# Decoder layer on one core: key and query parts reordered, attention stacks loaded in other row groups

**Profile.** The page is one execution under the profiler, slowest core; times in us unless marked ns, Lnnn a source line. Parts: engine busy times, 40 slices in busy tenths (PEclk is TensorE's granted clock), DMA queues, the critical chain, the costliest instruction groups (busy, mean ns, idle before and its releaser), DMA issues.

```text
span 880.4 us, 31487 instructions
## 1 busy us (share of the span) xinstructions
PE 676.6 (77%) x13293; PEld 555.9 (63%) x13293; DVE 465.6 (53%) x815; ACT 439.7 (50%) x667; POOL 456.8 (52%) x709
## 2 busy tenths in 40 slices
PE   2357765879778788879688877979898979887683
PEld 2345654667657677668567665868686767665462
DVE  6675353647545456547455454747575656451410
ACT  3042543646546475637455454737574746544230
POOL 7213533255646465755636564565756545644415
PEclk9677887989879799979889798979998989885655
DMA  4753555456545556654656555574757563323000
GB/s 118 98 89 60 104 153 95 139 95 152 96 104 128 108 130 126 140 114 119 96 128 121 106 112 107 139 115 126 129 154 118 133 104 96 101 62 101 10 25 12
DMA packets 86077, 93.81 MB, mean 107 GB/s; under 512 B 16034, under 2 KB 76532, under 8 KB 82868
## 3 DMA queue, kind: packets, MB, share of 16 engines
q1 hardware_dynamic: 85940, 91.81, 49.6%
HBM read 53.32 MB, written 37.40 MB: 103 GB/s over the span
## 4 chain that ended last, share of the span: by engine, by line
PE 44%; DMA 19%; POOL 10%; DVE 8%; issue 8%; SPq 7%; ACT 4%; POOLq 0%; DVEq 0%; ACTq 0%
DMA ck_stack<-ck_scr 14%; PE csums L509 6%; PE proj L302 5%; POOL xn L931 5%; DMA qk_stack<-qk_scr 4%; PE score_exp L494 4%; PE proj L324 4%; SPq L779 4%; PE score_max L368 3%; PE proj L528 3%; PE proj L537 3%; ACT cprobs L1179 2%; PE proj L468 2%; PE sums L433 2%; PE score_max L381 2%
## 5 line engine op out<-in xcount | busy, mean ns | idle before, releaser
L1455 DVE TENSOR_REDUCE cneg_max<-score_max 128x8 f32<-128x616 f32 x128 | 102.0, 797 | 123.4 <-PE score_max L478 123.1
L1179 ACT ACTIVATE cprobs<-score_exp 77x1024 f32<-77x1024 f32 x128 | 129.8, 1014 | 63.3 <-PE score_exp L494 61.7
L931 POOL TENSOR_SCALAR xn<-x,mean,root 128x128 f32<-128x128 f32 x192 | 151.3, 803 | 6.5 <-POOL root L923 6.2
L1455 DVE TENSOR_REDUCE neg_max<-score_max 128x8 f32<-128x1024 f32 (+1 forms) x96 | 117.0, 1219 | 44.2 <-PE score_max L381 27.1
L1179 ACT ACTIVATE probs<-score_exp 128x1024 f32<-128x1024 f32 x96 | 98.0, 1021 | 41.2 <-PE score_exp L399 34.0
L908 POOL TENSOR_TENSOR both<-stats 128x8 f32<-128x8 f32 x48 | 10.2, 212 | 191.1 <-DVE stats L1387 191.1
L478 PE MATMUL score_max<-ck_stack,cq_stack 51*128 51x77 bf16 x1024 | 44.0, 211 | 61.6 <-DMA ck_stack<-ck_scr 58.5
L509 PE MATMUL csums<-cprobs,cv_heads 77*32 77x128 f32 x2048 | 88.2, 303 | 2.5 <-ACT cprobs L1179 2.5
L478 PEld LDWEIGHTS score_max<-ck_stack,cq_stack 51*128 51x128 bf16 x1024 | 27.8, 102 | 76.8 <-DMA ck_stack<-ck_scr 62.6
L302 PE MATMUL proj<-ident,xn 128*128 128x128 f32 x192 | 37.7, 327 | 45.1 <-POOL xn L931 36.7
L494 PE MATMUL score_exp<-cq_stack,ck_stack 53*77 53x128 bf16 x1024 | 60.7, 242 | 11.5 <-ACT cprobs L1179 5.9
(11 more groups left out here) (142 smaller groups left out, 1435.9 us busy)
## 6 DMA issues: line engine op xcount, KB each, us to landing
qk_stack<-qk_scr SPq DMA_DIRECT2D x32, 384.0 KB
cq_stack<-cq_scr SPq DMA_DIRECT2D x64, 192.0 KB, 4.1
qk_stack<-qk_scr SPq DMA_DIRECT2D x32, 256.0 KB
ck_stack<-ck_scr SPq DMA_DIRECT2D x64, 122.7 KB
qk_scr<-q_parts SPq DMA_DIRECT2D x16, 384.0 KB, 2.8
qk_scr<-k_parts SPq DMA_DIRECT2D x16, 384.0 KB, 2.9
cq_scr<-cq_parts SPq DMA_DIRECT2D x16, 384.0 KB, 3.4
x<-in_x_dram SPq DMA_DIRECT2D x16, 256.0 KB, 3.3
```

The source lines that it names most:

```text
L931: nc.gpsimd.tensor_scalar(xn[n][:, b, :], src[:, b, :], mean[n][:, b:b + 1], root[n][:, b:b + 1], ALU.subtract, ALU.mult).then_inc(ln_out[ ...
L1179: nc.scalar.activation(dst, src, ACT.Exp).then_inc(exp_done, 1)
L1455: nc.vector.tensor_reduce(dst, src, AX_X, ALU.max, negate=True).then_inc(max_taken, 1)
```

**Starting point.**

- time, median of 3 runs: 896.49 us (888.1 to 898.86)
- span of the profiled execution: 880.4 us (no whole time is shown for that execution alone)
- busy: TensorE, VectorE, ScalarE, GpSimd: 77%, 53%, 50%, 52%
- mean granted TensorE clock: 0.842
- DMA queue of the program: 85940 packets, 91.81 MB, 49.6% of 16 engines
- chain that ended last: TensorE 44%, DMA 19%, GpSimd 10%, VectorE 8%, "issue" 8%, SP 7%, ScalarE 4%

**Computes.**

```python
x = x + self_attn(layernorm(x))               # softmax over the last 64 keys, 16 heads of 8
x = x + cross_attn(layernorm(x), ctx, mask)   # scores + mask * -100, 77 keys, biases
x = x + ffn(layernorm(x))                     # sigmoid(xr @ Wr.T) * (relu(xk @ Wk.T)**2 @ Wv.T)
```

**Modification.** The three parts are stored in the order middle, high, low (in `k_parts` and `ck_parts` it was low, middle, high, in `q_parts` and `cq_parts` high, middle, low). The six groups of 8 rows then are three runs of two parts, for queries and for keys. `load_self` makes one DMA of 16 rows for each run and side: six instead of three, keys first. Rows of `qk_scr` get 128 more columns (`PAD`), so that the eight heads of a row are eight separate pieces of 1 KB. The cross stores carry 2, 2 and 2 parts instead of 3, 2 and 1. The cross keys are loaded as 48 rows and, by two more DMAs, the 3 rows of the mask.

```diff
-RUNS_Q = ((0, 3, 0), (3, 2, 0), (5, 1, 0))
-RUNS_K = ((0, 3, 0), (3, 2, 1), (5, 1, 2))
+MID, HI, LO = range(3)
+RUNS_Q = ((0, 2, 0), (2, 2, 1), (4, 2, 0))
+RUNS_K = ((0, 2, 0), (2, 2, 0), (4, 2, 1))
...
-    qk_scr = scratch("qk_scr", [NQ, 2, 3, DH, H, NT])
+    qk_scr = scratch("qk_scr", [NQ, 2, 3, DH, H, NT + PAD])
...
             def max_upper(q, u, m):
-                pe.wait_ge(self_in[u], 48 * q + 48)
+                pe.wait_ge(self_in[u], 96 * q + 96)
...
             def cross_max(q, u, b):
-                pe.wait_ge(ck_in[u], 32 * q + 32)
+                pe.wait_ge(ck_in[u], 64 * q + 64)
...
-                sp.dma_start(qk_scr[q][1].rearrange("c d n s -> (d n) c s"), k_parts[:, :, :]).then_inc(k_stored, 16)
+                sp.dma_start(qk_scr[q][1][:, :, :, 0:NT].rearrange("c d n s -> (d n) c s"), k_parts[:, :, :]).then_inc(k_stored, 16)
...
             def load_self(q, u):
...
-                for (c, n, first_q), (_, _, first_k) in zip(RUNS_Q, RUNS_K):
-                    src = bass.AP(tensor=flat.tensor, offset=flat.offset + first_q * DH * row + u * UT,
-                                  ap=[[row, DH * n], [(3 + first_k - first_q) * DH * row, 2], [1, UT]])
-                    r = ROW0 + DH * c
-                    sp.dma_start(qk_stack[r:r + DH * n, u].rearrange("r t j i b s -> r t (j i b s)"), src)\
-                        .then_inc(self_in[u], 16)
+                for side, runs in ((1, RUNS_K), (0, RUNS_Q)):
+                    rows_of = qk_scr[q][side].rearrange("c d n s -> (c d) n s")
+                    for c, n, first in runs:
+                        r = ROW0 + DH * c
+                        sp.dma_start(qk_stack[r:r + DH * n, u, side].rearrange("r j i b s -> r (j i) (b s)"),
+                                     rows_of[DH * first:DH * first + DH * n, H // U * u:H // U * u + H // U, 0:NT])\
+                            .then_inc(self_in[u], 16)
...
-                    sp.dma_start(dst[HALF * j:HALF * j + rows, u].rearrange("r i b s -> r (i b s)"),
-                                 scr[q][:, u, j].rearrange("r i s -> r (i s)")).then_inc(landed[u], 16)
+                    sp.dma_start(dst[HALF * j:HALF * j + NROWS, u].rearrange("r i b s -> r (i b s)"),
+                                 scr[q][0:NROWS, u, j].rearrange("r i s -> r (i s)")).then_inc(landed[u], 16)
...
             def load_ck(q, u):
-                load_cross(ck_scr, ck_stack, ROWS_BIAS, ck_stored, ck_in, q, u)
+                load_cross(ck_scr, ck_stack, ck_stored, ck_in, q, u)
+                for j in range(J):
+                    r = HALF * j + NROWS
+                    sp.dma_start(ck_stack[r:r + 3, u].rearrange("r i b s -> r (i b s)"),
+                                 ck_scr[q][NROWS:ROWS_BIAS, u, j].rearrange("r i s -> r (i s)"))\
+                        .then_inc(ck_in[u], 16)
...
-                nc.gpsimd.tensor_tensor(parts[:, slot, :], rest[:, :], parts[:, 1, :], ALU.subtract).then_inc(lo, 1)
+                nc.gpsimd.tensor_tensor(parts[:, LO, :], rest[:, :], parts[:, MID, :], ALU.subtract).then_inc(lo, 1)
```

**Outcome.** Faster: a run takes 11.7% less time than it did.

The changed kernel takes **783.53 us** (median of 4 runs, 782.97 to 783.77) against 893.91 us (4 runs, 888.1 to 898.86) for the kernel before: a ratio of **0.8832, 95% interval 0.8785 to 0.8879**. The ratio is of the runs within 1.5% of the fastest of the same kernel, so it is not the quotient of the two medians. The forecast was 786. The profiled execution took 783.65 us, its span is 781.6 us, against a span of 880.4 us before: 98.8 us less.

A forecast was written before the change was run, and what follows sets the result against it. TensorE was held by waits for cross-attention keys, low clock after holes, and missing instructions. 880.4 - 53 - 30 + 7 - 6 - 29 = 769.4 us of span, plus 16.1, gives 786 us; range 750 to 850.

The forecast's parts named there:

- `xn`: TensorE's wait for GpSimd's normalized rows, 1.08 us in the step shown: stays, as a chain of fixed length.
- new wait at L368: TensorE would wait there for the self load, 0.5 us in each of 14 steps: +7 us.
- Key rows: Cross-key load as four DMAs: TensorE's wait for `ck_stack` falls from 58.5 us to 0.4 a step, -53 us.
- Clock: TensorE's stretch after each `ck_stack` wait at full clock, 2.2 us a step on average: -30 us.
- Missing instructions: TensorE's holes (30.2 us) and the low clock after them (27.5 us): half is gained, -29 us.
- Self load: Six DMAs of 16 rows in 1 KB pieces land 9.2 us after first issue instead of 11.2.
- Start: The three self loads on the chain at the start gain 2.0 us each: -6 us.
- The 16.1 us: Amount by which the median time before, 896.5 us, exceeds the profiled span; added to the forecast span.
- 1 (the self load takes over): Self load still takes 11.2 us, TensorE waits 2.3 us at L368, clock falls there: 847 us in all; chance 0.15.
- 2 (all holes go): Self load lands in 5.5 us, instructions always come in time: 738 us in all; chance 0.15.
- 3: Small pieces clog the self load, the wait at L368 grows: slower, 914 us or more; chance 0.05.
- 4: The 3-row mask DMAs land as late as the 51-row ones did: 890 us in all; chance 0.05.

The follow-up runs named there:

- e1_ck_split_alone: The kernel before with only the cross keys loaded as 48 rows and 3 mask rows, self loads as before: 826.45 us, ratio 0.9392.
- e2_self_alone: The changed kernel with the cross keys loaded as 51 rows again, the new self loads kept: 843.59 us, ratio 0.9617.
- e6_eighth_of_self: The changed kernel, but from the second quad on each self-load DMA carries only the first of its eight 1 KB pieces: 779.71 us, ratio 0.879.

**Why the prediction came out right.**

The time was right to 2.5 us, the mechanism of its largest term was right, and two errors of 12 and 14 us, in the span and in the step from span to time, cancelled: that is luck. Inside the span there is more of it: the holes and the clock came out 27.5 us worse than forecast, the waits for `ck_stack`, at L368 and for `xn` 22.1 us better. The terms, in us of span:

| term | forecast | measured |
|---|---|---|
| waits for `ck_stack` | -53 | -58.1 |
| low clock (after those waits -30, half of that after the holes -13.8) | -43.8 | -33.8 |
| holes (half of 30.2) | -15.1 | +2.4 |
| new wait at L368 | +7 | -3.3 |
| start | -6 | -1.4 |
| `xn` | 0 | -6.7 |
| rest, end of program | 0 | +2.1 |
| span | 769.4 | 781.6 |
| median of the runs over the span | +16.1 | +1.9 |

The -29 of the prediction for missing instructions stands here as its two halves, -15.1 and -13.8.

**Key rows.** Right in place, cause and nearly in size. Four DMAs in 1.61 us (forecast 1.5), no wait left, and 48 rows against 51 alone 0.70 against 2.39 us.

**Clock.** Right in kind: the stretch behind the old wait is at 1.00. The amount was too large by 10 us: the term took each low stretch as gained in full, and the stretch between the output projections still has a clock of 0.96. That the 30 shorter holes cost the rest is argued, not shown. `e1_ck_split_alone` suggests that the -30 did not belong to the key rows alone: with all `ck_stack` waits gone its TensorE is busy 556.1 us (in the longest of its four executions), only 7.1 less than before, with a clock of 0.91 beside new waits and holes.

**Missing instructions: the step that failed.** The holes are missing instructions, and the self loads' bytes make them; both were said rightly. What was wrong is that 1 KB pieces would halve them. Piece size does nothing (29.7 us with 8 KB pieces, 30.7 to 36.2 with 1 KB), and their sum did not fall. Two effects were left out that work against each other: six loads of 16 rows shrink the holes (33.8 to 10.9 in `e2_self_alone`), and a TensorE that no longer waits for keys meets the self load with the next blocks of its instructions (10.9 to 36.2 when that wait goes too; 19.8 of these 25.3 us in the blocks with a key wait and right behind them).

**Self load.** The load's length was right (7.1 us of packets for 7.5 forecast), issuing was not (3.77 us for 2.1, by one long issue). The wait at L368 did not come. In the step shown, the load landed 8.5 us after its first issue, at 336.98, where 9.2 were forecast. TensorE reached L479 2.8 us after the first issue, as forecast (419.81 - 416.98); from there to L369 it needed 7.9 us, where 6.1 were forecast, and 1.47 of the difference is the hole at 338.39. Without that hole it would have been there at 337.6, still after the landing. So it was the margin that the forecast had slightly wrong, and the holes only widen it: of the 14 such loads of half 0 from the third quad on, 11 landed early enough for a TensorE without any of its stops on the way.

**Start.** The first two of the three loads have left the chain that ended last, but the first output projection ends only 1.4 us sooner: there the chain now goes over VectorE's clearing of the stacks (L1339, L1350) and GpSimd's normalization. The third load lies in the stretch behind; it is still on the chain, at 104.97 for 6.22 us instead of 9.54.

**`xn`.** Put at nothing, as a chain of fixed length. Its waits moved by -6.7 us here, which no run explains, and by +18.3 in `e6_eighth_of_self`: it is the next limit.

**The 16.1 us.** The step from span to time was wrong. The profiled execution of the changed kernel took 783.65 us, 2.05 more than its span. Of the kernel before, every run beside the experiments took 1.95 to 3.15 us more than its own span, so the profiled execution with its span of 880.4 took some 883 us (an estimate): a short one, since the others took 888.1 to 898.86. To add the whole difference between a median and one span as a constant was an error; over all runs both kernels scatter by 10 us and more (the changed one from 776.11 to 791.7), and why was not tried.

**Rivals.** 1 (the self load takes over) is what the key rows do alone, 826.45 us, and the new self load is what prevents it. 2 (all holes go) failed, and `e6_eighth_of_self` shows that 738 us would not have come of it: 779.71 with 4.9 us of holes. 3 failed: 1 KB pieces cost nothing. 4 failed: no wait for the masks.

**What to carry over.**

When a wait goes, ask what it had been hiding: here the self load went past while TensorE stood for the keys, and without that wait TensorE's instruction blocks met it: 25 us came back as holes. Give a DMA a row count that spreads over all engines even at the price of a second small DMA (alone, 51 rows took 2.39 us, 48 rows 0.70 and 3 rows 0.33), and do not merge loads only to have fewer. A profiled span and the median of other runs are two samples; their difference is no constant to add.

**What the chip showed that was not expected.**

- TensorE stands for instructions at the borders of blocks of 256, 0.2 to 6.6 us at a time: 30 to 47 us in all, between the output projections, with the keys in time and the self loads in neighbouring rows, 4.9 us when seven eighths of the self loads' bytes are left out.
- Rows three partitions apart instead of neighbouring: one issue 0.63 instead of 0.44 us alone, six loads 12 to 18% shorter in two rounds, and in the kernel a third of the holes.
- Three larger loads with the same packet time as six (6.8 and 6.7 us) cost some 18 us more in the kernel.
- One 16-row load alone moves 193 GB/s (second round 164), six of them, neighbouring rows each, 131 to 139. The Trainium skill's "SBUF — State Buffer", section "Door 1: The DMA port swizzle", measured 104 for 16 neighbouring rows at 1 MiB: the trace differs for one load of 131 KB, and six loads to three such groups come near it inside the kernel, with other traffic (786 KB in 7.1 us, 111 GB/s).
